# Two of 32 rows of attention logits made in quarters during the joint first stage of a four-layer graph kernel

## The diff under test

Row tiles 8 and 20 of layer 2 (`BEFOREHAND`) are made in the joint first stage, each in four quarters of 128x1024: eight jobs, beside units 10, 14, ... 38. For each job ScalarE's queue loads the quarter of `adj` (and, once for two jobs, the quarter of f2), GpSimd makes the penalty in bfloat16, VectorE does the three passes, and the quarter is stored to memory. Both finished rows are loaded into their slots of the ring when their turn comes, and only the exponential is left to do. The two buffers of the jobs lie in the upper half of the half of `f2_bc` that held the tenth unit buffer, so `PARTS` is 9, and the units run one less ahead (`LEAD` 7, was 8), with the steps tied to it moved by one. The penalties of the other 30 rows stay on ScalarE, issued two made rows ahead. The attention's additions come after row 6, 11, 15, 19, 24, 28 (before: 6, 10, 14, 18, 22, 26, 30), and the last two after all rows. GpSimd's loop over blocks in the first stage is written out, and one semaphore is merged into another.

```diff
-PARTS = 10
+PARTS = 9
 LAST_PARTS = 8
-LEAD = 8
+LEAD = 7
+BEFOREHAND = (8, 20)
+JOBS = 4 * len(BEFOREHAND)
+JOB_STEP = 4
+LOAD_AT, PENALTY_AT, STORE_AT = 8, 10, 11
 TURN_LAG = 5
 WIDE = 6
 AHEAD = 2
+PENALTY_BLOCK = [AHEAD + (PENALTY_AT + JOB_STEP * n - LEAD) // WIDE for n in range(JOBS)]
+ATTENTION_AFTER = [BT * b + 6 + sum(r <= BT * b + 6 for r in BEFOREHAND) for b in range(NB - 1)]
+LATER = [r for r in range(NT) if r not in BEFOREHAND]
-RESULT_AT = [3, 8] + [WIDE * b + PARTS - 8 for b in range(2, NB)]
-ROWS_AT = [6] + [WIDE * b + PARTS - 4 for b in range(1, NB)]
-TURNED_AT = [7] + [WIDE * b + PARTS - 2 for b in range(1, NB)]
+RESULT_AT = [3, LEAD] + [WIDE * b + PARTS - 8 for b in range(2, NB)]
+ROWS_AT = [LEAD - 2] + [WIDE * b + PARTS - 4 for b in range(1, NB)]
+TURNED_AT = [LEAD - 1] + [WIDE * b + PARTS - 2 for b in range(1, NB)]
...
+        part_pen = E[:, 384:896].bitcast(BF16)
+        f2_part, row_part = f2_bc[:, 2048:3072], f2_bc[:, 3072:4096]
...
             def load_row(r):
-                sp.dma_start(row_of(r), adj_v[:, r, :]).then_inc(row_in[r % RS], 16)
+                if r in BEFOREHAND:
+                    sp.wait_ge(part_out, 16 * JOBS)
+                    sp.dma_start(row_of(r), first_rows[:, BEFOREHAND.index(r), :]).then_inc(row_in[r % RS], 16)
+                else:
+                    sp.dma_start(row_of(r), adj_v[:, r, :]).then_inc(row_in[r % RS], 16)
...
+            def load_part(n):
+                q, i = divmod(n, len(BEFOREHAND))
+                cols = slice(N // 4 * q, N // 4 * (q + 1))
+                if i == 0:
+                    act.wait_ge(f2_moved, 16)
+                    act.wait_ge(t_ok, n)
+                    act.dma_start(f2_part, f2_row[cols].partition_broadcast(P)).then_inc(part_in, 16)
+                if n:
+                    act.wait_ge(part_out, 16 * n)
+                act.dma_start(row_part, adj_v[:, BEFOREHAND[i], cols]).then_inc(part_in, 16)
+
+            def store_part(n):
+                q, i = divmod(n, len(BEFOREHAND))
+                act.wait_ge(l_ok, n + 1)
+                act.dma_start(first_rows[:, i, N // 4 * q:N // 4 * (q + 1)], row_part).then_inc(part_out, 16)
...
                 inverse(k)
+                if job_of(k, STORE_AT) is not None:
+                    store_part(job_of(k, STORE_AT))
+                if job_of(k, LOAD_AT) is not None:
+                    load_part(job_of(k, LOAD_AT))
...
-                if r + 2 < NT:
-                    penalty(r + 2)
+                if r in LATER[:-2]:
+                    penalty(LATER[LATER.index(r) + 2])
...
+            def logits_part(n):
+                q, i = divmod(n, len(BEFOREHAND))
+                r = BEFOREHAND[i]
+                if n == 0:
+                    dve.wait_ge(f1_ok, 1)
+                dve.wait_ge(part_in, 16 * (n + q + 2))
+                dve.wait_ge(pen_ok, n + 1)
+                nc.vector.scalar_tensor_tensor(row_part, f2_part, f1_col[:, r:r + 1], row_part,
+                                               ALU.add, ALU.mult).then_inc(t_ok, 1)
+                dve.wait_ge(t_ok, n + 1)
+                nc.vector.tensor_tensor_reduce(out=row_part, in0=row_part, in1=part_pen, scale=1.0, scalar=-3.0e38,
+                                               op0=ALU.subtract, op1=ALU.max,
+                                               accum_out=mx_parts[:, 4 * i + q:4 * i + q + 1]).then_inc(mx_ok, 1)
+                dve.wait_ge(mx_ok, n + 1)
+                nc.vector.scalar_tensor_tensor(row_part, row_part, SLOPE2, row_part, ALU.mult, ALU.max)\
+                    .then_inc(l_ok, 1)
+                if n == JOBS - 1:
+                    maxima_of_parts()
...
             def unit(k):
                 if k + 2 < NU:
                     mask(k + 2)
                 square(k)
+                if job_of(k, PENALTY_AT) is not None:
+                    logits_part(job_of(k, PENALTY_AT))
...
             for r in range(NT):
-                logits(r)
+                if r not in BEFOREHAND:
+                    logits(r)
                 if r == 1:
                     end_block1(NB - 1)
-                if r >= BT and r % BT == 2:
-                    add_attention(r // BT - 1)
-            add_attention(NB - 1)
+                if r in ATTENTION_AFTER:
+                    add_attention(ATTENTION_AFTER.index(r))
+            for b in range(NB):
+                if b == NB - 1 or ATTENTION_AFTER[b] >= NT:
+                    add_attention(b)
...
+            def part_penalty(n):
+                pool.wait_ge(part_in, 16 * (n + n // len(BEFOREHAND) + 2))
+                if n:
+                    pool.wait_ge(mx_ok, n)
+                else:
+                    pool.wait_ge(s_gmm, NB)
+                nc.gpsimd.tensor_scalar(part_pen, row_part, 0.0, math.exp(LNBIG), ALU.is_equal, ALU.mult)\
+                    .then_inc(pen_ok, 1)
+
+            for b in range(NB):
+                if b:
+                    for n in range(JOBS):
+                        if PENALTY_BLOCK[n] == b:
+                            part_penalty(n)
                 block_rstd(0, b)
```

More of the change, by code:

```diff
@@ L18 @@
+import math
 from contextlib import ExitStack
@@ L84, in gnn_kernel @@
     f2_row = nc.dram_tensor("f2_row", (N,), F32, kind="Internal").ap()
+    first_rows_dram = nc.dram_tensor("logits_beforehand", (len(BEFOREHAND) * P, N), F32, kind="Internal").ap()
+    first_rows = first_rows_dram.rearrange("(t p) j -> p t j", p=P)
     table4_rows = table4_dram.rearrange("(t p) d -> p t d", p=P)
@@ L126, in gnn_kernel @@
         ve1, nmean1, rstd1, nmr1 = (wide[:, 32 * i:32 * (i + 1)] for i in range(4))
-        W0x, W0n, W1 = E[:, 0:128], E[:, 128:256], E[:, 256:384]
-        b1_bc = E[:, 512:640]
-        Wf = E[:, 640:896]
+        W0x, W1, b1_bc = E[:, 0:128], E[:, 128:256], E[:, 256:384]
+        Wf, W0n = E[:, 384:640], E[:, 640:768]
+        part_pen = E[:, 384:896].bitcast(BF16)
+        f2_part, row_part = f2_bc[:, 2048:3072], f2_bc[:, 3072:4096]
+        mx_parts = col[:, 20:28]
+        mx_two = col[:, 28:32]
+        mx_before, neg_before, nm_before = col[:, 20:22], col[:, 22:24], col[:, 24:26]
         dsum = E[:, 1024:2048]
@@ L200, in raw_of, with job_of @@
             return A[:, STREAMS + k % RAWS, :]
+        def job_of(k, first):
+            n, rest = divmod(k - first, JOB_STEP)
+            return n if rest == 0 and 0 <= n < JOBS else None
         def squared_on_vector(k):
@@ L229, in gnn_kernel @@
         consts = sem("consts")
+        part_in, part_out = sem("part_in"), sem("part_out")
         early_in = sem("early_in")
@@ L233, in gnn_kernel @@
         row_in = [sem(f"row_in{s}") for s in range(RS)]
-        s_bn, s_stat, s_rstd, s_pool = sem("s_bn"), sem("s_stat"), sem("s_rstd"), sem("s_pool")
+        s_stat, s_rstd, s_pool = sem("s_stat"), sem("s_rstd"), sem("s_pool")
         s_h, s_turned, s_ht, s_gmm, s_g = (sem(n) for n in ("s_h", "s_turned", "s_ht", "s_gmm", "s_g"))
@@ L819, in penalty @@
             def penalty(r):
+                i = LATER.index(r)
                 act.wait_ge(row_in[r % RS], 16 * (r // RS + 1))
-                if r >= 2:
-                    act.wait_ge(mx_ok, r - 1)
-                elif r == 1:
+                if i >= 2:
+                    act.wait_ge(mx_ok, JOBS + i - 1)
+                elif i == 1:
                     act.wait_ge(used[1], LAST_OF_PART0 + 1)
@@ L827, in penalty @@
                     act.wait_ge(deg_mm, NB)
-                nc.scalar.activation(pen[r % 2], row_of(r), ACT.Exp, scale=-STEEP, bias=lnbig_c).then_inc(pen_ok, 1)
+                    act.wait_ge(mx_ok, JOBS)
+                nc.scalar.activation(pen[i % 2], row_of(r), ACT.Exp, scale=-STEEP, bias=lnbig_c).then_inc(pen_ok, 1)
+            def load_part(n):
[12 more added lines that the diff above has]
+                act.dma_start(first_rows[:, i, N // 4 * q:N // 4 * (q + 1)], row_part).then_inc(part_out, 16)
             act.wait_ge(dconst, 8)
@@ L848, in weights @@
             def weights(r):
-                act.wait_ge(l_ok, r + 1)
-                nc.scalar.activation(row_of(r), row_of(r), ACT.Exp, bias=nm[:, r % RS:r % RS + 1],
+                if r in BEFOREHAND:
+                    act.wait_ge(row_in[r % RS], 16 * (r // RS + 1))
+                    shift = nm_before[:, BEFOREHAND.index(r):BEFOREHAND.index(r) + 1]
+                else:
+                    act.wait_ge(l_ok, JOBS + 1 + LATER.index(r) + 1)
+                    shift = nm[:, r % RS:r % RS + 1]
+                nc.scalar.activation(row_of(r), row_of(r), ACT.Exp, bias=shift,
                                      accum_out=rsum[:, r:r + 1]).then_inc(p_ok, 1)
@@ L1006, in first_stats @@
                     op = nc.vector.bn_stats(st0[:, t, :], X[:, t, :])
-                op.then_inc(s_bn, 1)
-                dve.wait_ge(s_bn, i + 1)
+                op.then_inc(s_stat, 1)
+                dve.wait_ge(s_stat, 8 * i + 1)
```

(43 more changed lines are left out.)

## The computation

```python
h = relu(layernorm(x)); x = x + relu(concat([h, adj @ h]) @ W.T + b)          # layer 0

h = relu(layernorm(x))                                                        # layer 1
mask = (adj < 0.5) & ~eye(N);  r = where(mask, adj, 1.0)
S = where(mask, exp(-(1.0 / r - 1.0 / mu) ** 2 / (2.0 * sigma ** 2)), 0.0)
x = x + S @ (h @ W + B)

h = relu(layernorm(x))                                                        # layer 2
f1 = (inlayer2 @ W1.T) @ w2 + b2;  f2 = (inlayer2 @ W1.T) @ w3 + b3           # independent of x
logits = adj * (f1[:, None] + f2[None, :])
coefs = softmax(leaky_relu(logits, 0.01) - 1e9 * (1 - (adj > 0)), axis=1)
x = x + coefs @ h

h = relu(layernorm(x))                                                        # layer 3
z = leaky_relu(lap_mul(adj, h) @ W1 + b1, 0.1);  d2 = squared distances of all pairs of z
S = exp(-sqrt(d2) / 2), only the 4 nearest of each row kept
x = x + lap_mul(S + adj, h) @ W2 + b2
```

## The kernel as it stood

| | before |
|---|---|
| median of three runs | 1785.62 us |
| the profiled execution, its own time | 1784.75 us |
| its span in the trace | 1783.1 us |
| TensorE matmul busy | 1649.6 us (93%) |
| VectorE busy | 1312.1 us (74%) |
| ScalarE busy | 1015.1 us (57%) |
| GpSimd busy | 319.6 us (18%) |
| DMA | 362.11 MB, mean 203 GB/s |

### Profiler output for the unedited kernel

The page is one execution under the profiler, slowest core; times in us unless marked ns, Lnnn a source line. Parts: engine busy times, 40 slices in busy tenths (PEclk is TensorE's granted clock), DMA queues, the critical chain, the costliest instruction groups (busy, mean ns, idle before and its releaser), DMA issues.

```text
span 1783.1 us, 16465 instructions
## 1 busy us (share of the span) xinstructions
PE 1649.6 (93%) x5732; PEld 936.4 (53%) x5732; DVE 1312.1 (74%) x1255; ACT 1015.1 (57%) x819; POOL 319.6 (18%) x241
## 2 busy tenths in 40 slices
PE   6979999999897588898888999999999999999998
PEld 4634444444343477787777865444444444444443
DVE  4789877788879999999999913212399999953231
ACT  3588888887999988889878721000244544400000
POOL 1000000000215102120121212000001011067770
PEclk9989999999998799999999999999999999999999
DMA  9788887787563244354444549888500000099994
GB/s 328 266 291 307 278 286 271 276 286 281 194 206 137 94 149 169 146 210 171 172 163 150 178 169 315 281 282 278 189 0 0 12 0 12 31 329 362 364 357 135
DMA packets 158573, 362.11 MB, mean 203 GB/s; under 512 B 8481, under 2 KB 17569, under 8 KB 154289
## 3 DMA queue, kind: packets, MB, share of 16 engines
q1 hardware_dynamic: 112466, 276.86, 44.3%
q10 hardware_dynamic: 40176, 69.74, 11.7%
q0 software_dynamic: 5872, 14.75, 2.5%
HBM read 355.01 MB, written 6.31 MB: 203 GB/s over the span
## 4 chain that ended last, share of the span: by engine, by line
PE 57%; DVE 19%; issue 12%; ACT 9%; DMA 1%; SPq 0%; POOL 0%; DVEq 0%; ACTq 0%; POOLq 0%
PE ps L461 22%; PE ps L435 11%; PE ps L448 10%; DVE work L1256 6%; PE ps L669 4%; DVE adj_ring L1178 3%; DVE adj_ring L1175 3%; ACT adj_ring L850 3%; PE ps L566 3%; DVE work L1260 1%; ACT work L860 1%; PE ps L493 1%; ACT work L828 1%; DMA x_feat<-in_x 1%; ACT work_small L828 1%
## 5 line engine op out<-in xcount | busy, mean ns | idle before, releaser
L669 PE MATMUL ps<-work 128*128 128x512 f32 x512 | 261.8, 593 | 1.0 <-issue 0.7
L435 PE MATMUL ps<-adj_ring,table_a 128*128 128x512 f32 x512 | 230.7, 597 | 1.5 <-DMA adj_ring<-in_adjT 1.5
L574 PE MATMUL ps<-work,table_a 128*128 128x256 f32 x1024 | 226.3, 380 | 2.6 <-ACT table_a L766 2.6
L461 PE MATMUL ps<-adj_ring,table_a 128*128 128x512 f32 x512 | 221.3, 593 | 0.7 <-ACT table_a L946 0.7
L448 PE MATMUL ps<-work,table_b 128*128 128x512 f32 x432 | 199.0, 609 | 14.5 <-ACT work L808 14.5
L574 PEld LDWEIGHTS ps<-work,table_a 128*128 128x128 f32 x1024 | 192.6, 191 | 27.2 <-ACT table_a L766 2.9
L566 PE MATMUL ps<-ident,adj_ring 128*128 128x128 f32 x1024 | 138.3, 293 | 72.4 <-ACT work L860 42.5
L461 PE MATMUL ps<-adj_ring,table_b 128*128 128x512 f32 x448 | 195.8, 594 | 0.0
L566 PEld LDWEIGHTS ps<-ident,adj_ring 128*128 128x128 f32 x1024 | 123.0, 150 | 96.8 <-ACT work L860 50.7
L1349 POOL TENSOR_TENSOR small<-small,columns 128x4 f32<-128x4 f32 x16 | 57.9, 3620 | 619.0 <-DVE small L1072 619.0
L461 PEld LDWEIGHTS ps<-adj_ring,table_a 128*128 128x128 f32 x512 | 96.9, 190 | 119.8 <-issue 119.8
(11 more groups left out here) (171 smaller groups left out, 2202.7 us busy)
## 6 DMA issues: line engine op xcount, KB each, us to landing
adj_ring<-in_adjT SPq DMA_DIRECT2D x184, 1024.0 KB, 7.0
adj_ring<-in_adjT ACTq DMA_DIRECT2D x64, 1024.0 KB, 5.7
adj_ring<-in_adj SPq DMA_DIRECT2D x32, 2048.0 KB, 7.7
work<-in_adjT SPq DMA_DIRECT2D x8, 1024.0 KB, 10.2
work<-in_inlT SPq DMA_DIRECT2D x8, 512.0 KB, 13.8
x_feat<-in_x SPq DMA_DIRECT2D x4, 512.0 KB, 10.2
f_bc<-f_row SPq DMA_DIRECT2D x1, 2048.0 KB
table_plain<-h_stage POOLq DMA_DIRECT2D x8, 256.0 KB, 5.8
```

The lines of the kernel that those rows point to most:

```text
L435: mm = nc.tensor.matmul(bank(0), Ga[:, CT * c + k, :], A[:, n % STREAMS, k * BW:(k + 1) * BW], start=False, stop=c == NC - 1 and k == CT - 1)
L461: mm = nc.tensor.matmul(acc(b), G[:, CT * c + k, :], src(c, k), start=(c == 0 and k == 0), stop=(c == NC - 1 and k == CT - 1))
L574: mm = nc.tensor.matmul(acc2[:, h * 256:(h + 1) * 256], Ga[:, j, :], src[:, j - NT // 2 * part, :], start=j == 0, stop=j == NT - 1)
L669: nc.tensor.matmul(bank(b), z_st[u], zT[:, j * BW:(j + 1) * BW], start=True, stop=False)
```

## Measured

Change in run time: +4.1%.

The changed kernel takes 1856.76 us (median of four runs, 1855.14 to 1857.69) against 1784.23 us for the kernel before (median of four): a ratio of 1.0407, 95% interval 1.039 to 1.0425. It is 72.5 us slower. The profiled execution has a span of 1855.2 us, 72.1 us more than before.

The account below looks back on a forecast made before the run. VectorE was taken to bound the logits, TensorE the first stage's stream, ScalarE the tail. Sum: 1785.6 - 22 (logits) + 3 (stream) + 6 (tail) = about 1773 us, 8 times in 10 between 1762 and 1788 us.

Parts of the forecast that it names:

- VectorE sets the pace in the logits, and ScalarE and TensorE catch up on two rows less (26.9 us) out of the time in which they wait: Layer 2 logits: VectorE is busy 56.24 of 57.1 us a group; two rows less save up to 26.9 us, about 22 net.
- penalties issued two rows ahead and additions one row later cost about 5 us of stalls: Layer 2 logits: the short penalty lead and later additions cost about 5 us, leaving a gain of about 22 us.
- the eight quarter rows (the jobs) cost 3 us in the stream: First stage: passes of 4.5 us a block fit VectorE's free 9.3; GpSimd's penalty and added transfers may stall, 3 us.
- one unit of layer 1 more is left for the tail, 5.8 us: Tail, where ScalarE is busy 69.62 of 70 us: one unit less ahead adds 5.8 us on the path.
- The strongest way to a slower kernel: Stream delayed some 2 us a job, half the logits' gain held back: -11 + 16 + 6, about 1797 us; slower 0.14.

## Review

### Why the prediction was wrong

The prediction was 1773 us, 11 us faster; the kernel took 1856.8 us, 72.5 us slower.

**The main cause.** Moving the attention's additions (VectorE adds a finished group of four rows to x and takes its statistics) to later rows costs most of it: 45.6 us of the changed kernel's layer 2 stage, from the first logits to the last product (524.6 us, and 479.0 us with these additions alone put back to their old rows). The same places put into the old kernel, with no row made beforehand, slow it from 1784.4 to 1839.1 us. In each group ScalarE, in its fixed order, comes to the normalisation of the last group's rows after the third row. It then needs VectorE's addition and GpSimd's statistics. Before, the addition stood after the same row and ScalarE waited 4.6 us in the whole stage. Now it stands one row later three times, two rows later twice and one row later at the end, and ScalarE waits 61.9 us. ScalarE makes the penalties too, only two rows ahead and behind that wait, so VectorE waits 65.3 us (41.3 + 24.0) for them. VectorE saved the passes over two rows, 2 x 13.45 = 26.9 us of work, and got 65.3 us of waiting: 38.4 us more. With 3.2 us more that it waits for the last exponentials (7.2 against 4.0) this is about the 41.1 us that the stage grew.

**Step: VectorE sets the pace in the logits, and ScalarE and TensorE catch up on two rows less (26.9 us) out of the time in which they wait.** This failed as well, by some 17 us. VectorE's busy share was read rightly (56.24 of 57.1 us). But with the additions alone put back VectorE skips the two rows and then waits 11.1 and 13.0 us for TensorE's turned result, at the first addition behind each of them. The slack of ScalarE, 33.3 us of waiting for logits, was no time to catch up in: this wait fell to 17.9 us, while ScalarE's wait for the parts that TensorE turns rose from 19.0 to 32.5 us. The stage gets 4.5 us shorter (483.5 to 479.0), not 22. The slack was also read a little high: from row 8 on it is 21.7 us in six groups, 3.6 us each, where the prediction has 4.6.

**Step: penalties issued two rows ahead and additions one row later cost about 5 us of stalls.** This is the term that failed most. The 5 us were worked out from no row of the trace. Measured, the later additions cost 45.6 us: a wait of ScalarE in each of six groups, 4.1 to 17.5 us long. For the fifth and sixth addition the shift is two rows, not one, because the diff adds up the rows made beforehand. VectorE can run ahead of ScalarE only as far as there are penalties, and these are never more than two made rows ahead. The trace of the kernel before showed how tight this was: the addition began just when ScalarE's exponential of the third row did (954.79 and 954.91 us), and ScalarE already waited up to 0.9 us for GpSimd's statistics.

**Step: the eight quarter rows (the jobs) cost 3 us in the stream.** This failed too: the six blocks of the stream grew by 25.7 us. The free time of VectorE (9.3 us a block against 4.5 us of passes) was right as a sum and wrong as an argument, since the work is ordered, and since two of the blocks hold two jobs each (6.7 us). Six of the eight penalties stand on GpSimd right behind a block's statistics, and for three of these VectorE had already come to the job: it waited 3.6 to 3.8 us each time, and ScalarE up to 8.3 us, since its store waits for the passes. The prediction named this chain and priced it, with the transfers, at the 3 us. These three blocks are the long ones (59.1, 59.6 and 56.9 us). At the end of such a block TensorE waited 5.6 us for a table of VectorE's. With the penalties made by ScalarE, 15.9 of the 25.7 us went away. The other 9.8 us come with the jobs' passes, transfers and the store's place in ScalarE's order; which of these, no run separated. On TensorE they are 5.3 us of gaps, waiting for VectorE's table, and 4.5 us more of busy time at a granted clock down to 0.97. Nine buffers and the shorter lead alone lengthen the blocks by only 0.6 us.

**Step: one unit of layer 1 more is left for the tail, 5.8 us.** In the old kernel, nine buffers with the shorter lead alone cost 6.2 us. This term was right in size, but only 3.0 us of it show in the tail, so its place was half wrong.

**The strongest way to a slower kernel**, as told, was that VectorE, waiting for GpSimd, delays the stream by 16 us, and that ScalarE's order holds back half of the gain in the logits, at 1797 us. Both mechanisms happened, larger: the stream lost 25.7 us, and ScalarE's order turned the gain into a loss of 41.1 us, where this way still had a gain of 11.

With the additions at their old rows and the jobs' penalties made by ScalarE, the changed kernel takes 1795.3 us: 61.5 of the 72.5 us are these two parts. What is left over the old kernel, some 10.6 us, is by the stages 9.8 us in the blocks, 2.1 us ahead of them, 2.7 us in the tail and 0.8 us behind layer 2, less 4.8 us gained in layer 2. So even then two rows made ahead of time do not pay for themselves here.

### What to carry to other kernels

Work taken from the busiest engine pays only if the engines that take turns with it can run ahead by as much; before counting a saved row as time, look for what each of the others waits for next, in its own order, and how far ahead its inputs are issued. A step that sits in the middle of another engine's fixed order has a latest time; moved one or two rows past it, the step cost that engine 4 to 18 us here in every round. A sum of free time in a window does not show that new work fits: price the chain through each engine's order, a slow small operation on the way above all.

### What the runs showed of the hardware

The same GpSimd power on 128x4 (of the attention's statistics) took 5.07 to 5.10 us beside VectorE's long passes with two inputs and 1.03 us when VectorE stood idle. Timeline of the kernel before, then of the kernel after at a place where VectorE waited for a penalty:

```profile
958.08 4.48 DVE L1175 SCALAR_TENSOR_TENSOR adj_ring<-f_bc,small,adj_ring 128x4096 f32<-128x4096 f32 x1
958.36 5.08 POOL L1349 TENSOR_TENSOR small<-small,columns 128x4 f32<-128x4 f32 x1 [25.60 <-DVE small L1072]
```

```profile
967.24 1.03 POOL L1436 TENSOR_TENSOR small<-small,columns 128x4 f32<-128x4 f32 x1 [46.54 <-DVE small L1123]
```

The operation beside VectorE ends at 963.4 us, 0.9 us after VectorE's pass does (962.6 us), as if it began only then. The Trainium skill, "SBUF — State Buffer", section "Who interferes with whom", says that a VectorE instruction with two inputs in SBUF contends with a GpSimd instruction that reads SBUF; the traces agree. So each step of GpSimd in a chain can last as long as a pass of VectorE: around row 14 of the kernel after the two steps took 5.10 and 3.44 us, of the 11.4 us that ScalarE stood there; with VectorE idle they took 1.03 and 0.20 us.

GpSimd's penalty of 128x1024 (a comparison and a product, bfloat16 out) took 3.64 to 5.74 us, the 3.64 us while VectorE stood waiting for it, where each of VectorE's passes over the same quarter took 1.22 to 1.28 us.

Two executions lost some 9 us before the first block's copy, in a stretch that none of the edits to the changed kernel touches: the one with the additions put back and the one with the jobs' penalties on ScalarE. Windows of the kernel after, then of the one with its penalties on ScalarE:

```profile
30.00:60.00 30.00, 27.81 (x130) 17.52 (x129) 21.54 (x44) 6.41 (x16) 2.06 (x2) 1.00 0.97 348
```

```profile
30.00:60.00 30.00, 25.01 (x86) 15.22 (x85) 15.69 (x36) 5.37 (x13) 2.05 (x2) 0.77 0.85 304
```

The granted clock was 1.00 in one and a mean of 0.77 in the other, a mix of the levels of 2.4 and 1.2 GHz, with TensorE about equally busy in the 30 us ahead (16.64 and 17.24 us). Not all of the delay is the clock's: in the later one a load of x landed 2.4 us later (at 32.0 and not 29.6 us). The clock was low right behind that, at 0.61 and 0.50 in the two stretches of 6 us from 36 us on. For differences of some microseconds the lengths of the stages say more than the whole times.
